# A four-part graph network on one core: hops, norms, attention linear and isomorphism layer kept with nodes along the free axis, and bank registers computed ahead

### What does this kernel compute?

```python
def _layernorm(x): m, v = mean(x, -1), var(x, -1); return (x - m) / sqrt(v + 1e-5)
# L0: three hops
for _ in range(3):
    emb = segment_sum(edge_weight[:, None] * emb[src], dst); acc = acc + emb
x = _layernorm(x + acc / 4)
# L1: attention, 4 heads of 32
Wh = x @ W.T + b
e = leaky_relu((Wh @ att_src.T)[src] + (Wh @ att_dst.T)[dst], 0.2); e = exp(e - max(e))
alpha = e / segment_sum(e, src)[src]
x = _layernorm(x + segment_sum(Wh[src][:, None, :] * alpha[:, :, None], dst).reshape(N, 128))
# L2: isomorphism layer (GIN)
h = (segment_sum(x[src], dst) + x) @ W1 + b1
h = relu(batchnorm(h) * gamma + beta)
x = _layernorm(x + relu(h @ W2 + b2))
# L3: three layers with max, min, std and var over edges
h = x
for l in range(3):
    h = elu(_layernorm(pna_layer(h, src, dst, weights[l])) * ln_g[l] + ln_b[l])
x = _layernorm(x + h)
```

### Which lines change?

The features stay turned (x_t, features on the partitions) from the inputs to the end, and x_n, nodes on the partitions, is kept beside it only where a spread wants it. The rows' norm becomes `FeatureNorm`: by chunks of 400 nodes a product with a centring matrix, a square, a product with an averaging matrix, a logarithm, an exponential and a multiplication. The hops with their turns and norm are one block with one unrolled ring; so are the attention's linear part with its first pass, and the isomorphism layer with the norms on both sides and the layers' preparation. Weights come turned from the inputs' layout. In the building, the next window's bank registers are computed after a window's first products, and read without a copy.

```diff
@@ build_adjacency, TensorE @@
-                    at_cells = pe.snap(cell_bank, min_val=0, max_val=PAIR * (PAIRS - 1))
-                    at_blocks = pe.snap(block_bank, min_val=512, max_val=PAIR * (PAIRS - 1) + 512)
+                    at_cells = bass.RuntimeValue.of_register_unchecked(cell_bank, min_val=0, max_val=PAIR * (PAIRS - 1))
+                    at_blocks = bass.RuntimeValue.of_register_unchecked(block_bank, min_val=512, max_val=PAIR * (PAIRS - 1) + 512)
...
                     with pe.If_eq(begins, q * GRP + i):
-                        pe.reg_add(cell_bank, cell_bank, PAIR)
-                        pe.reg_alu(cell_bank, cell_bank, PAIR * PAIRS - 1, ALU.bitwise_and)
-                        pe.reg_add(block_bank, cell_bank, 512)
+                        w = pe.snap(window, min_val=1, max_val=NWIN + 1)
+                        pe.reg_mov(cell_bank, next_cells)
+                        pe.reg_mov(block_bank, next_blocks)
                         pe.reg_mov(begins, next_begin)
-                        pe.reg_add(window, window, 1)
-                        w = pe.snap(window, min_val=1, max_val=NWIN + 1)
 
                         pe.wait_ge(s_free, w)
                         matmuls(q, i, True)
                         pe.load(next_begin, st["ends_row"][0:1, bass.ds(w + 1, 1)])
                         pe.reg_sub(next_begin, next_begin, turn_at)
+                        pe.reg_add(window, window, 1)
+                        pe.reg_add(next_cells, next_cells, PAIR)
+                        pe.reg_alu(next_cells, next_cells, PAIR * PAIRS - 1, ALU.bitwise_and)
+                        pe.reg_add(next_blocks, next_cells, 512)
@@ FeatureNorm @@
+    def centre(self, pe, i):
...
+        pe.matmul(self.bank(i, 0), self.st["centre"][:, :], chunk(self.source, i), start=True, stop=True).then_inc(self.centred.sem, 1)
+    def square(self, act, i):
...
+        act.activation(self.squares[i % 3], self.bank(i, 0), ACT.Square).then_inc(self.squared.sem, 1)
+    def vary(self, pe, i):
...
+        pe.matmul(self.bank(i, 1), self.st["average"][:, :], self.squares[i % 3], start=True, stop=True).then_inc(self.varied.sem, 1)
+    def log(self, act, i):
...
+        act.activation(self.roots[i % 3], self.bank(i, 1), ACT.Ln, bias=self.st["eps_col"][:, 0:1]).then_inc(self.logged.sem, 1)
+    def power(self, act, i):
...
+        act.activation(self.roots[i % 3], self.roots[i % 3], ACT.Exp, scale=-0.5).then_inc(self.rooted.sem, 1)
+    def scale(self, dve, i):
...
+        dve.tensor_tensor(chunk(self.out, i), self.bank(i, 0), self.roots[i % 3], ALU.mult).then_inc(self.normed.sem, 1)
@@ light_hops, TensorE @@
+                for hop in range(HOPS):
+                    for t in range(NT):
...
+                        for c in range(NC):
+                            if hop and t == 0 and c < NG:
+                                copied(pe, hop - 1, c)
+                            last = pe.matmul(banks(st)[:, c, :], tile(xn, t), chunk(ring[:, g % RING, :], c), start=t == 0, stop=t == NT - 1)
...
+                            for q, t in enumerate(group_tiles(k)):
+                                last = pe.transpose(ps[:, k, q * P:(q + 1) * P], tile(et, t), st["ident"][:, :])
@@ attention, TensorE, in the block of the first pass @@
+                    for c in range(NC):
+                        pe.matmul(ps[0:HD, c, 0:CHUNK], wt[:, :], chunk(xt, c), start=True, stop=True).then_inc(s_lin, 1)
...
+                            pe.matmul(ps[:, n % AHEAD, 0:CHUNK], att_wide[:, h, :], chunk(wh_t, c, HD), start=True, stop=True).then_inc(s_dst, 1)
@@ isomorphism, after its spread, TensorE @@
+                for c in range(NC):
+                    pe.wait_ge(s_h0, c + 1)
+                    pe.matmul(banks(st)[:, c, :], w[:, 0, :], chunk(et, c), start=True, stop=True).then_inc(s_l1, 1)
...
+                for i in range(NC):
+                    if i + 2 < NC:
+                        mix(i + 2)
+                    leave.centre(pe, i)
+                    if i >= 1:
+                        leave.vary(pe, i - 1)
@@ isomorphism, SyncE @@
+                sp.dma_start(st["layer_w"][:, 0, :], io["layer_weights"][:, 0, :]).then_inc(s_weights, 16)
+                sp.wait_ge(s_flat, 16)
+                sp.wait_ge(s_used, NT)
+                for i in range(3):
+                    sp.dma_start(ring[:, i, :], st["scalers"][i:i + 1, :].to_broadcast((P, NP))).then_inc(s_wide, 16)
```

More of the change, by code:

```diff
@@ L86, in windows_and_steps @@
         s_sidx, s_keys, s_tr, s_cols, s_split = (sem(n) for n in ("sidx", "keys", "turned", "columns_out", "pieces_out"))
-        s_sgat = [sem(f"edges_in{g}") for g in range(SG)]
-        s_index, s_unit, s_uout = sem("block_index"), sem("unit_made"), sem("unit_rows")
+        s_sgat = [st["keep"].enter_context(nc.semaphore(f"p0_edges_in{g}")) for g in range(SG)]
+        s_index, s_unit, s_uout = sem("block_index"), sem("unit_made"), st["keep"].enter_context(nc.semaphore("p0_unit_rows"))
+        s_rows = sem("rows_in")
         unit = sb("unit", [UNIT, BLOCK // UNIT, BLOCK], BF16)
@@ L267, in build_adjacency @@
         s_onehot, s_made, s_step, s_free = (sem(n) for n in ("onehot", "made", "step_summed", "window_copied"))
-        s_fetched = [sem(f"blocks_in{i}") for i in range(TURN)]
+        s_fetched = [st["keep"].enter_context(nc.semaphore(f"p1_blocks_in{i}")) for i in range(TURN)]
         s_cout = [sem(f"c_out{i}") for i in range(2)]
@@ L433, in mark_nodes @@
     zero_row = sb("zero_row", [1, P], FP32)
-    s_const, s_last, s_dst, s_chain, s_index, s_rows, s_end, s_pen, s_out = (
-        sem(n) for n in ("const", "last", "dst", "chain", "index", "rows", "ends", "pens", "out"))
+    s_const, s_chain, s_index, s_end, s_pen = (sem(n) for n in ("const", "chain", "index", "ends", "pens"))
+    s_last, s_dst, s_rows, s_out = (st["keep"].enter_context(nc.semaphore("nodes_" + n)) for n in ("last", "dst", "rows", "out"))
     def pool_part(pool):
@@ L571, in spread @@
[L571 to L614, removed]
@@ L617, in flip @@
[L617 to L650, removed]
@@ L653, in empty_alone @@
[L653 to L683, removed]
-    multiplied.passed(NC)
-    copied.passed(NC)
@@ L896, in attention @@
+        pen = (st["x_n"], st["buf_e"])
+        with nc.sbuf_tensor("gat_best_junk", [P, HEADS, NP], BF16) as junk, nc.sbuf_tensor("gat_carrier", [P, 1], FP32) as carrier:
             ring = st["ring"]
@@ L917, in _ @@
                 def _(dve):
+                    dve.tensor_copy(att_wide[:, :, :], att_t[:, HEADS:2 * HEADS].unsqueeze(2).to_broadcast((HD, HEADS, P))).then_inc(s_wide, 1)
+                    for c in range(NC):
+                        dve.wait_ge(s_lin, c + 1)
+                        dve.tensor_scalar(chunk(wh_t, c, HD), st["ps"][0:HD, c, 0:CHUNK], bias[:, 0:1], None, ALU.add).then_inc(s_wh, 1)
                     def add_source(t, slot):
                         dve.wait_ge(seen.sem, seen.at(t * HEADS + HEADS))
+                        if isinstance(t, int) and t == 0:
+                            dve.wait_ge(s_src_in, 1)
                         dve.tensor_tensor(now[:, slot, :], now[:, slot, :], dyn_tile(a_src, t, HEADS), ALU.add).then_inc(sig["dve"].sem, 1)
@@ L1072, in attention, with sb, sem @@
                 s.passed(n)
-    empty_alone(nc, st, out)
-    flip(nc, st, out, xt)
-    on_vector(nc, st, lambda dve, link: link(dve.tensor_tensor(x[:, :], x[:, :], xt[:, :], ALU.add)))
-    norm_rows(nc, st, x)
 def isomorphism(nc, io, st):
-    sig, x = st["sig"], st["x"]
-    agg, ht = st["buf_a"], st["buf_b"]
-    with nc.sbuf_tensor("gin_w", [P, 2, P], FP32) as w, nc.sbuf_tensor("gin_vecs", [P, 4], FP32) as vecs:
-        params = sig["params"]
+    xn, xt, et, ring, ps = st["x_n"], st["x_t"], st["buf_e"], st["ring"], st["ps"]
+    w, vecs = st["gin_w"], st["gin_vecs"]
+    with ExitStack() as ctx:
+        def sb(name, shape, dt=FP32):
+            return ctx.enter_context(nc.sbuf_tensor("gin_" + name, shape, dt))
+        def sem(name):
+            return ctx.enter_context(nc.semaphore("gin_" + name))
+        stats = sb("stats", [P, NC, 6])
+        cols = sb("cols", [P, 6])
+        ends = sb("ends_rows", [NT, 2, P])
+        ends_c = sb("ends_columns", [P, 2, NT])
+        before_c = sb("ends_before", [P, 2, NT])
+        scalers = sb("scaler_rows", [NT, 3, P])
+        degree = sb("degree_rows", [NT, P])
+        no_edge_row = sb("no_edge_row", [1, 2, FEAT])
+        marks_f = sb("store_marks_f", [1, NG])
+        marks_i = sb("store_marks_i", [1, NG], INT32)
+        s_loaded = [sem(f"loaded{i}") for i in range(RING)]
+        s_used, s_back, s_turned, s_h0, s_l1, s_h1, s_chain, s_bn, s_act, s_l2, s_h2 = (
+            sem(n) for n in ("used", "back", "turned", "h0", "mixed1", "h1", "chain", "batch", "activated", "mixed2", "h2"))
+        s_ends, s_marks, s_src, s_small, s_var, s_root, s_flat, s_wide, s_weights, s_rest, s_fill, s_degree, s_log, s_scalers = (
```

(151 more changed lines are left out.)

603 lines of the change are left out of this document (296 added, 307 removed).

### What does the profiler show before the change?

One profiled execution on the slowest core, in us unless ns is written; L12 is line 12 of the kernel. 1 busy time (PEld: TensorE's weight loads), 2 busy tenths in 40 slices (PEclk: granted clock), 3 DMA queues, 4 the chain that ended last, 5 costly groups with the idle time before them and its releaser, 6 DMA issues. The chain is left out here.

```text
span 6162.6 us, 68792 instructions
## 1 busy us (share of the span) xinstructions
PE 4298.9 (70%) x18076; PEld 2478.1 (40%) x18077; DVE 3742.0 (61%) x4042; ACT 1977.6 (32%) x3489; POOL 2993.2 (49%) x3009
## 2 busy tenths in 40 slices
PE   5888778995006777695677767777777776777766
PEld 3444434553001222253444444444444444444443
DVE  7988762003998999804555555655555565555556
ACT  0122220002217888603333332333333333333332
POOL 5777751000000000003777777377777737777772
PEclk9999998995558999997898898889898898888897
DMA  2455568771323111164888888378888838888882
GB/s 57 120 160 166 183 191 290 272 269 54 117 96 127 57 58 53 39 248 157 254 250 252 250 248 245 107 249 250 252 249 254 246 106 248 249 252 252 249 254 78
DMA packets 724453, 1156.69 MB, mean 188 GB/s; under 512 B 74911, under 2 KB 578952, under 8 KB 704766
## 3 DMA queue, kind: packets, MB, share of 16 engines
q1 hardware_dynamic: 619758, 935.41, 45.1%
q0 software_dynamic: 104592, 220.10, 14.0%
HBM read 749.33 MB, written 405.88 MB: 187 GB/s over the span
## 5 line engine op out<-in xcount | busy, mean ns | idle before, releaser
L1423 POOL DMA_INDIRECT gathered<-P,src_cols x2352 | 2228.3, 947 | 716.4 <-issue 689.1
L1545 DVE TENSOR_TENSOR_SCAN running<-pen_rows,running,ps 128x512 f32<-128x512 bf16 x1170 | 1434.2, 1267 | 1309.6 <-PE ps L1471 1279.8
L1597 ACT COPY run_rows<-ps 128x512 f32<-128x512 f32 x1176 | 631.0, 588 | 2050.6 <-PE ps L1434 2050.6
L1464 PE MATMUL ps<-span_counts,powers 128*128 128x448 f32 x2100 | 1016.0, 612 | 33.9 <-ACT powers L1577 16.9
L1471 PE MATMUL ps<-ident,gathered 128*128 128x128 f32 x2352 | 421.2, 307 | 800.3 <-DMA gathered<-P,src_cols 799.3
L1064 PE MATMUL ps<-gat_share,gat_message 128*32 128x400 f32 x1600 | 557.5, 502 | 524.0 <-ACT gat_message L1006 524.0
L1471 PEld LDWEIGHTS ps<-ident,gathered 128*128 128x128 f32 x2352 | 297.6, 156 | 1171.0 <-DMA gathered<-P,src_cols 931.9
L1434 PE MATMUL ps<-ident,running 128*128 128x128 f32 x4704 | 731.5, 307 | 24.7 <-DVE running L1545 24.4
L313 POOL DMA_INDIRECT blocks_fetched<-unit_rows,step_block_index x496 | 642.5, 1295 | 216.8 <-issue 129.8
L1434 PEld LDWEIGHTS ps<-ident,running 128*128 128x128 f32 x4704 | 632.9, 160 | 36.5 <-issue 26.6
L590 PE MATMUL ps<-ring,stat 128*128 128x400 f32 x1600 | 550.0, 507 | 76.4 <-DMA ring<-A_blocks 47.1
(11 more groups left out here) (305 smaller groups left out, 4516.7 us busy)
## 6 DMA issues: line engine op xcount, KB each, us to landing
extremes<-run_rows SPq DMA_DIRECT2D x588, 512.0 KB
pen_rows<-pens SPq DMA_DIRECT2D x294, 512.0 KB
ring<-A_blocks SPq DMA_DIRECT2D x75, 1600.0 KB, 8.1
span_counts<-C SPq DMA_DIRECT2D x525, 224.0 KB, 4.7
ring<-C SPq DMA_DIRECT2D x50, 1600.0 KB, 6.9
C<-stage_c SPq DMA_DIRECT2D x25, 1600.0 KB, 7.6
A_blocks<-stage_a SPq DMA_DIRECT2D x25, 1600.0 KB
ring<-C SPq DMA_DIRECT2D x25, 1562.5 KB, 7.2
```

What stands on the lines that cost most here:

```text
L1423: pool.indirect_dma_start(out=got[:, step % GU, q, :], out_offset=None, in_=st["P"], in_offset=bass.IndirectOffsetOnAxis(ap=st["src_cols"] ...
L1464: last = pe.matmul(ps[:, SUM + i, 0:SPAN], powers[:, u % 2, i, :], counts[:, u, :], start=start, stop=isinstance(turn, int) and turn == TU ...
L1545: last = dve.tensor_tensor_scan(run[:, u % 2, i, :], pen[:, half, i, u % 2 * EI:(u % 2 + 1) * EI], ps[:, IN + u % 2, :], start, ALU.add, op)
L1597: act.copy(rows[:, u, :, i, :], ps[:, BACK + 2 * (u % 2) + i, :].rearrange("p (q f) -> p q f", f=FEAT)).then_inc(s_rows.sem, 1)
```

### How fast was the old version?

| what | us |
|---|---|
| time, median of three | 6161.21 (6158.68 to 6165.28) |
| the profiled execution | 6164.42, span 6162.6 |
| sorting and building, to the last product | 922 |
| three hops, first product to PSUM copied | 943.8 to 1396.9 |
| norm and turn in front of the attention | to 1434.3 |
| first attention pass begins, second begins | 1505, 1865 |
| attention's last product; next spread's first product | 2583; 2617.7 |
| that spread's last product (C) | 2753.9 |
| three layers, then the closing norm | 2857 to 6100, to 6162.6 |

### What happened to the run time?

New time over old: 0.9735, so faster.

The kernel after the change takes 5999.64 us (median of four, 5995.26 to 6001.51) against 6163.21 us before: ratio 0.9735, 95% interval 0.9718 to 0.9751, so about 164 us less. The forecast was 5987 us, with 5925 to 6045 as range. The profiled execution took 5999.65 us, with a span of 5997.8 us.

The account below looks back on a forecast made before the run. Layers and the attention's long passes keep their work; gains come from the building and the joints, where engines mostly wait for each other. 7 + 22 + 18 + 27 + 10 + 60 + 30 = 174 us off gives 5987 us, range 5925 to 6045.

Parts of the forecast that it names:

- The start of the hops: Between the last building product and the first hop's first product: the row load goes, about 7 us off.
- The hops: Between hops: copies and turns by chunks, ring still filled, leave 5 of 14.2 us, twice 11 us off.
- The norm behind the hops: After the third hop, until the normed rows are turned: eight chunk chains, 39 us become 21, 18 off.
- In front of the attention's first pass: Wide products stay at half clock, 43 us; load, penalty and first maxima run beside them, 27 us off.
- Behind the attention: From the attention to the next spread's first product: 34.7 us become 25, 10 off.
- Behind the last spread: To the first layer product: chunk-ordered batch norm, one barrier, weights and scalers loaded beneath; 101 us become 41, 60 off.
- The building: Window building: fewer register steps before a window's first product, 0.25 us each over 200 windows, 50 us of TensorE's; 30 off.
- The fear that the small products would all run at half clock: Everywhere, with costly signals and longer code holding up passes: all 174 us return plus 15, 6176 us; slower 0.02.

### Why was the prediction right, and where it was not?

The main cause: the stretches between the long stages (the joints) became shorter, because the steps in them now run beside each other by chunks and the next stage's transfers run beneath them. They gave about 152 of the 164 us that the kernel took less (6163.21 us before, 5999.64 after). With the building's registers put back as they were, the kernel took 6011.47 us, only 11.8 us more. With each step of a joint waiting for the whole step before it, it took 6063.5 us, 64 more. With the transfers held back until a joint was done, it took 6050.59 us, 51 more. With 27 blocks and their barriers added (the change removed 29, from 34 to 5) it took 6021.46 us, 22 more.

These three make 137 of the 152 us, but that sum looks better than it is. Some 16 of the 137 us fell into the three layers and the closing norm, whose code is the same in all these kernels and whose stretch scatters by 10 us; in the joints and the spreads by themselves the three returned about 124 of 154 us. Joint by joint they do not match either. Between the hops they returned 23 of 26 us and behind the last spread 48 of 64, but behind the third hop only 9.5 of 24, and behind the attention 21 where 9 had been gained. So running beside each other and the transfers beneath are shown as the larger part, and barriers as a smaller one. The remaining 30 us and more fit what else the change did: the norm by chunks in place of whole-buffer steps, additions and turns that are gone, and weights that come turned from the inputs (before, 48 products turned the layers' weights behind the last spread, 8.0 us). No run isolates these.

Point by point:

- The start of the hops, 7 us less by the row load that moved into the sorting: 6.9 measured.
- The hops, twice 11 us less: 26.3 measured. A joint takes 3.5 us, not the 5 that were forecast, and the products behind it start at full clock. With the ring of buffers for the table's tiles refilled only after the turns, TensorE waited 7.03 us for it in front of the third hop and the hops took 18 us more, so most of this term is the ring that is already filled.
- The norm behind the hops, 18 us less: 23.8 measured, up to the attention's first product. The forecast of 2 us for a chunk's chain of square, product, logarithm and multiplication is right (one multiplication follows the next by 2.0 us at full clock). The sum of before had stopped short of the weights' load and turn, about 4 us, which the change removed too.
- In front of the attention's first pass, 27 us less with the wide products still at half clock: 25.0 measured; these products took 40.5 us against 43.0. With each step waiting for the whole step before it, this stretch took 18 us more.
- Behind the attention, 10 us less: 8.9 measured.
- Behind the last spread, 60 us less: 63.6 measured, the largest term. With the steps apart this joint took 60.3 us, and with late transfers 57.9 us, where it takes 37.6 us; before it took 101.2 us.
- The building, 30 us less: 12.3 measured, and this is the step that failed. The forecast put TensorE's 120 us of idle for its own issue ahead of each window's first product, and took 0.25 us off it for each of 200 windows by fewer register steps in that place. In the trace of before only 4.4 of these 120.3 us stand there; 114.1 us stand one step later, ahead of the first product of the step behind the one that opens a window. What sets that idle is thus all that its queue does from the branch that opens a window to the next branch, wherever the products stand in it, and the register load behind the first products belongs to it. The register steps ahead of the products did shrink as forecast, from 0.50 to 0.27 us, but two register instructions only moved behind them, and a window's start has nine entries besides the products before and after. From branch to branch the queue took 1.35 us before and 1.33 after (medians).
- The rest of the 12.3 us may come from the steps that open no window: their list has the same entries, but without the two copies it is 0.02 us shorter at each of some 790 steps. How the 12.3 us divide between the two is not shown.
- The price of an instruction was not the error. Seven more of them ahead of the first product, 0.71 us more from branch to branch, cost 117 us, 0.083 us each in each window; three that had vanished would have been the 0.25 us of the forecast. A second register load behind the first products, with a subtraction and a maximum, 0.49 us more from branch to branch, cost 108 us (0.54 us a window). So the work costs in either place.
- The Trainium skill, page "DMA: Bandwidth & Descriptors", section "Latency and other measured facts", gives a `tensor_load` a floor of about 600 ns. This trace does not agree: TensorE's register load took 296 ns at least and 304 ns in the median (201 of them, 1.2 us at most), and the measured time decides here.

The forecast of 5987 us thus came out 13 us low. Against it the building gave 18 us less and the layers and the closing norm took 3 us more, while the joints gave some 11 us more; that leaves 9 us. Half of the other 4 us is the base: the forecast took its 174 us off 6161 us, and the kernel before took 6163 us beside the result. The total came near in part because errors of both signs met; the mechanism (steps beside each other, transfers beneath) was right for the larger part of the joints, which carry 144 of the 174 us, and wrong for the building.

The fear that the small products would all run at half clock was not borne out. In the norm behind the hops the granted clock was 0.99, in the joint behind the last spread 0.90, and only the attention's wide products stayed near half.

### What carries over to other kernels?

Where busy times fill two thirds of a span and the long stages are saturated, sum the stretches between them at the same events; here seven joints gave 152 us. A joint shrinks by three separate means, which have their own prices: chunk-wise waits (64 us here, 59 of them seen in the joints), transfers issued before the joint starts (51 us), and fewer barriers (0.6 to 0.8 us each). Before counting on a wait, look for where it stands: here nearly all of the idle stood one step behind the place that the change made lighter. When counting register work, read the queue's entries in the trace: a source line may have none of its own there, a moved instruction is not a removed one, and an experiment that adds values that nobody reads adds nothing.

### What did the runs show of the hardware?

- A barrier over all engines with a 60 ns instruction between costs 0.60 us by the trace and 0.8 us in the total. A part of the difference is TensorE's clock falling in the pause: four half products behind nine barriers took 3.04 us instead of 1.90.
- One register instruction more at a window's start costs 0.083 us in the total and holds TensorE's queue for 0.10 us, though its record shows 36 ns. A register load is recorded with 0.30 us in the median, but 64 of 201 in the kernel before took over 0.5 us, mostly near 1 us (1.2 us at most); a second one with its arithmetic cost 0.54 us.
- With that second load the granted clock from 100 to 900 us fell from 1.00 to 0.97: it dropped to half 15 times for a short while. With the seven register instructions it stayed at 1.00, though TensorE was busy no more (626 against 630 of these 800 us); its longest pause for its own issue was 1.8 us there, 1.6 us in after and 2.7 us with the second load.
- The attention's wide products, which fill 32 of 128 rows, stay at or near half clock in both kernels: 0.50 before, with TensorE busy all 43.0 us, and 0.56 after, with TensorE busy 60.5 of 62 us (1369 to 1431 us). In the joint behind the last spread, where the products fill all 128 rows, it was 0.90.
- Register values that nobody reads leave no entry in TensorE's queue: eight steps or a second load, unread, gave 5999.76 and 5998.32 us against 5999.64.
